# VectorE takes the rotary multiplies of a later unit between the maxima and the normalisations; GpSimd adds ahead of its shift

## The chip, the cores and the metric

The kernel runs on one core of a Trainium2 chip. The metric is the device time of one execution in microseconds (us); the time of a kernel is the median of its runs. On a core five engines run their own instruction streams side by side and wait for one another through semaphores: TensorE (PE; its weight loads are PEld), VectorE (DVE), ScalarE (ACT), GpSimd (POOL) and SyncE (SP), which here only issues DMAs.

## The reference, cut to what matters

The input is normalised to `xn`. Two branches read `xn`, and the result is `x + s * silu(ffn)`. The branch `ffn` is a routed attention with a local attention in front of it; the local attention is the part that the change touches:

```python
def local_mha(x, ln_g, ln_b, w_qkv, w_lo):       # 4 batches of 512 rows, 16 heads of 64
    qkv = layernorm(x) @ w_qkv.T
    q, k, v = heads(qkv)
    q = q * cos + rotate_half(q) * sin           # rotary multiplies, then an add
    k = k * cos + rotate_half(k) * sin
    # windows of 64 queries; each sees its own window and the one before
    sim = q_window @ k_two_windows.T * DIM_HEAD ** (-0.5)
    sim = where(allow, sim, -1e30)
    attn = softmax(sim)                          # maxima, exponentials, normalisation
    return heads_joined(attn @ v_two_windows) @ w_lo.T
```

## The kernel before, in words

The program runs in three stages: the first branch (to about 240 us), the local attention (about 240 to 480 us), the routed attention (to the end). All engines' programs are written out by hand; the order in each engine's stream is the order in the source, and semaphores tie the streams together. There is no planner.

The local attention has `NU` = 32 units, four batches of eight pairs of heads. A unit `u` passes these steps:

- PE `b_scores(u)` (L970): two mask matmuls (L976) open the unit on PE, then 32 small matmuls (L992) write the scores into PSUM banks 4 and 5. It waits until ACT has read the scores of unit `u-1` (`exp_in`) and until the turned queries and keys of its unit are in place (`qk_placed`).
- DVE `b_max(u)` (L1775): two reductions, one a head. ACT `b_exp(u, h)` (L1382): eight exponentials with their sums. DVE `b_norm(u, h)` (L1781), twice: a reciprocal of four sums, a drain, and a multiply of 128x512 numbers in SBUF by the broadcast reciprocals (L1786).
- PE `b_turn_probs(u)` (L1004), ACT `b_probs(u)` (L1395), PE `b_mix(u)` (L1018), ACT `b_mixed(u)`, PE `b_out(u)` (L1031).
- The values: PE `b_values` (L966), ACT `b_valued` (L1406), and GpSimd `shifted` (L643): two copies with drains between, which lay the values of the previous window beside the own one.

Queries and keys run through a chain of their own, in half steps `s` (two units' queries for an even `s`, their keys for an odd one): PE `b_project(s)` (L894) writes PSUM banks 0 and 1; DVE `b_rope(s)` (L1738) multiplies them by the cosines and by the sines (L1745, each 128x1024 from PSUM into `rc` and `rs` in SBUF) and signals `roped`; GpSimd `add(s)` (L628) forms difference and sum from `rc` and `rs` (L641, two instructions of 128x512, all in SBUF) and signals `rot_in`; SP `place(j, qk, a)` (L529) copies the result into `qkT` with four DMAs (L535) for `a = 0` and four for `a = 1`. The scores of units `2j` and `2j+1` need half steps `2j` and `2j+1`. `b_project(s)` waits for `roped` of `s-1`, as the PSUM banks are one buffer; `b_rope(s)` waits for the add of `s-2`, and the add for the placing of `s-2`, as `rc`, `rs` and `rot` have two buffers each.

On PE one unit is, in order: `b_scores(u)`, `b_turn_probs(u-1)`, `b_out(u-2)`, `b_mix(u-1)`, `b_values(u+1)`, `b_project(u+4)`. On ACT: `b_probs(u-1)`, `b_exp(u, 0)`, `b_exp(u, 1)`, `b_mixed(u-1)`, `b_valued(u+1)`. On DVE before the change: `b_max(u)`, `b_norm(u, 0)`, `b_norm(u, 1)`, `b_rope(u+4)`; unit 2 also has a transpose. On GpSimd before the change: `shifted(u+1)`, `add(u+4)`, and for units 0 to 3 `pick_columns(u)` (L660, eight compares), at unit 4 a DMA, for units 4 to 23 one `gather` each (L667, an indirect DMA).

Of the kernel before, what the change touches and what calls it, by code (L numbers as in the profile page):

```python
# [113 lines left out]
def build(nc, dram, out):  # L114
    ctx = ExitStack()
    with ctx:
# [352 lines left out]
        NU = B * PAIRS  # L469
# [107 lines left out]
        def _(pool):  # L577
# [50 lines left out]
            def add(s):  # L628

                k, qk = s % 2, s % 2  # L630
                pool.wait_ge(sT_in, 2 if s == 0 else B)
                pool.wait_ge(roped, s + 1)
                if s >= 2:
                    for a in range(2):
                        pool.wait_ge(qk_placed[qk][a], PLACED * (s // 2))
                for f in range(2):
                    to, a, b = rot[:, k, f, :], rc[:, k, f, :], rs[:, k, 1 - f, :]
                    if qk == 1:
                        to = to.rearrange("p (r i t) -> p i r t", r=2, t=W)
                        a, b = (v.rearrange("p (i r t) -> p i r t", r=2, t=W) for v in (a, b))  # L640
                    pool.tensor_tensor(to, a, b, (ALU.subtract, ALU.add)[f]).then_inc(rot_in, 1)  # L641

            def shifted(u):  # L643

                pool.wait_ge(vB_in, u + 1)
                if u >= 2:
                    pool.wait_ge(ax_out, 2 * (u - 1))
                pool.tensor_copy(vS[0:W, u % 2], vB[0:W, u % 2])  # L648
                pool.drain()  # L649
                pool.tensor_copy(vS[W:P, u % 2, 1:BLK], vB[W:P, u % 2, 0:BLK - 1]).then_inc(vS_in, 1)  # L650
                pool.drain()  # L651

            def pick_columns(b):

                if b == 0:
                    pool.wait_ge(qcode_in, 1)
                for j in range(BLK):
                    for g in range(G):
                        r = g * B + b
                        t = pool.tensor_scalar(OHQ[:, b * BLK + j, g * W:(g + 1) * W], iota[:, 0:W],  # L660
                                               qcode[:, j, r:r + 1], None, ALU.is_equal)
                t.then_inc(ohq_in, 1)

            def gather(g, b, k):

                at = kv_row(k + 1, g, b)
                pool.indirect_dma_start(XF[:, (1 - g) * B + b, k - 1, :], None, xrows,  # L667
                                        bass.IndirectOffsetOnAxis(ap=chosen[:, at:at + 1], axis=0)).then_inc(gathered[g * B + b], 16)
# [13 lines left out]
            add(1)  # L682
            shifted(0)
            add(2)
            add(3)
            pool.wait_ge(s_rows, 16)
            pool.wait_ge(w_in, W_W2C + 8)
            for u in range(NU):
                if u + 1 < NU:
                    shifted(u + 1)  # L690
                if u + 4 < NU:
                    add(u + 4)
                if u < B:
                    pick_columns(u)
                if u == B:
                    pool.wait_ge(xs0_in, 1)
                    pool.dma_start(k0rows, XS0.rearrange("p j b c -> p (j b c)")).then_inc(keys0_saved, 16)
                    pool.wait_ge(chosen_in, 1)
                if B <= u < B + B * KV_SETS:
                    gather(0, (u - B) // KV_SETS, 1 + (u - B) % KV_SETS)  # L700
# [857 lines left out]
        def _(dve):  # L1558
# [179 lines left out]
            def b_rope(s):  # L1738

                k = s % 2  # L1740
                dve.wait_ge(qk_out, s + 1)
                if s >= 2:
                    dve.wait_ge(rot_in, 2 * (s - 1))
                for to, table in ((rc, cos), (rs, sin)):
                    t = dve.tensor_tensor(to[:, k], ps[:, 0:2], table[:].unsqueeze(1).broadcast_to([P, 2, N]), ALU.mult)  # L1745
                t.then_inc(roped, 1)
# [28 lines left out]
            def b_max(u):  # L1775
                for h in range(2):
                    dve.wait_ge(sim_out[h], 2 * (u + 1))
                    dve.tensor_reduce(nmB[:, u % 2, BLK * h:BLK * (h + 1)], ps[:, 4 + h].rearrange("p (i n) -> p i n", n=P),  # L1778
                                      AX.X, ALU.max, negate=True).then_inc(max_in, 1)

            def b_norm(u, h):  # L1781
                at = slice(BLK * h, BLK * (h + 1))
                dve.wait_ge(exp_in, 2 * u + h + 1)
                dve.reciprocal(riB[:, at], rsB[:, u % 2, at])
                dve.drain()
                dve.tensor_tensor(pB[:, u % 2, at], pB[:, u % 2, at],  # L1786
                                  riB[:, at].unsqueeze(2).broadcast_to([P, BLK, P]), ALU.mult).then_inc(norm_in, 1)

            def keys_turned(it):

                g, b = divmod(it, B)
                dve.wait_ge(gathered[it], 16 * KV_SETS)
                if it > 0:
                    dve.wait_ge(keys_saved, 16 * it)
                dve.transpose(XS.rearrange("p j k c -> p k j c"),
                              XF[:, (1 - g) * B + b].rearrange("p k (j c) -> p k j c", c=Q)).then_inc(xs_in, 1)

            dve.wait_ge(pv_done, B)
            def picked(b):
                if b == 0:  # L1800
                    dve.wait_ge(qk_placed[1][1], PLACED * NG)
                dve.wait_ge(qsel_out, b + 1)
                dve.tensor_copy(qsel[:, :, b, :].rearrange("p g (j s) -> p g j s", s=W),
                                ps[:, b % 2, :].rearrange("p (j g s) -> p g j s", g=G, s=W)).then_inc(qsel_in, 1)

            b_rope(3)
            for u in range(NU):
                b_max(u)
                b_norm(u, 0)
                b_norm(u, 1)  # L1810
                if u == 2:
                    dve.transpose(XS0.rearrange("p j b c -> p b j c"),
                                  xhat[:, 0:NB:BLK, :].rearrange("p b (j c) -> p b j c", c=Q)).then_inc(xs0_in, 1)
                if u == NU - 2:
                    dve.wait_ge(rot_in, 2 * NU)
                    keys_turned(0)
                if u + 4 < NU:
                    b_rope(u + 4)
                elif u + 2 >= NU:
                    at = 2 * (u + 2 - NU)  # L1820
                    picked(at)
                    picked(at + 1)
# [177 lines left out]
```

## Time and profile before

| what | us |
|---|---|
| runs shown | 723.61, 722.10, 719.76; median 722.1 |
| span of the profiled execution, first to last instruction | 723.5 |
| PE / DVE / ACT / POOL busy over the span | 682.9 / 484.8 / 406.2 / 258.2 |
| L1786 DVE normalising multiply x64 | 55.1, mean 861 ns |
| L1745 DVE rotary multiply by cosines x32 | 39.0, mean 1218 ns |
| L641 POOL add x64 | 86.5, mean 1373 ns |
| L1388 ACT exponential x256 | 90.2, mean 381 ns |
| L1395 ACT copy of turned probabilities x64 | 35.3, mean 595 ns |
| L894 PE projections x128 | 60.7, mean 597 ns |

The profile gives the profiled execution by its span alone, 723.5 us; what lies around the span is not listed, and the highest of the three times, 723.61 us, is 0.1 us above it. Busy time of one engine overlaps that of the others. A line's mean mixes the instructions that ran alone with those that waited inside: where the mean lies above the shortest, the timeline shows which did.

### The profile page before, as it was taken

How to read it: one execution, taken by the hardware profiler on the slowest of the kernel's cores; microseconds unless marked ns; L12 is line 12 of the kernel's file. 1: busy time of each engine (PE TensorE's matmuls, PEld its weight loads, DVE VectorE, ACT ScalarE, POOL GpSimd, SP SyncE). 2: the span in 40 equal slices, each digit the busy share in tenths (PEclk: the TensorE clock that was granted, in tenths of full speed). 3: DMA queues.
4: the chain of work that ended last, by engine and by line, in shares of the span. 5: the costliest groups of instructions: out<-in, count | busy, mean ns of one | idle time of the engine just before them, and what ended most of it. 6: DMA issues, size and time to landing. Idle time of an engine off the chain costs nothing.

```text
span 723.5 us, 16674 instructions
## 1 busy us (share of the span) xinstructions
PE 682.9 (94%) x5792; PEld 546.4 (76%) x5792; DVE 484.8 (67%) x1041; ACT 406.2 (56%) x1488; POOL 258.2 (36%) x382
## 2 busy tenths in 40 slices
PE   4899999999999989999999999999899999999895
PEld 3677888887887666777777877788688788788674
DVE  6533333338888578877777777667778778877663
ACT  3354444442222466577667767767666766756751
POOL 2130000000000479767676767313545344333110
PEclk9999999999999999999999999999899999999999
DMA  8802000000000232233333333312656455545432
GB/s 252 323 1 65 1 0 0 0 0 0 0 0 1 59 90 60 78 90 78 95 83 86 83 84 86 86 38 74 194 175 197 154 171 168 159 143 166 132 108 67
DMA packets 66617, 65.97 MB, mean 91 GB/s; under 512 B 12368, under 2 KB 52400, under 8 KB 65904
## 3 DMA queue, kind: packets, MB, share of 16 engines
q1 hardware_dynamic: 60320, 45.90, 23.1%
q0 software_dynamic: 6224, 19.14, 7.5%
q8 instruction: 40, 0.66, 0.4%
q14 instruction: 33, 0.27, 0.1%
HBM read 29.50 MB, written 18.61 MB: 66 GB/s over the span
## 4 chain that ended last, share of the span: by engine, by line
PE 59%; POOL 10%; issue 9%; POOLq 8%; DVE 6%; ACT 4%; SPq 1%; DMA 1%; DVEq 1%; ACTq 0%
PE ps L833 10%; PE ps L845 9%; PE ps L1160 7%; PE ps L1094 6%; POOLq L649 6%; PE ps L1144 6%; PE ps L1135 6%; PE ps L820 4%; PE ps L814 4%; POOL early L641 3%; POOL stage L667 3%; ACT stage L1388 2%; POOLq L651 2%; POOL stage L648 2%; POOL early L660 2%
## 5 line engine op out<-in xcount | busy, mean ns | idle before, releaser
L1456 ACT ACTIVATE early<-ps,nmC 128x128 f32<-128x128 f32 (+1 forms) x224 | 77.7, 360 | 57.0 <-DVE nmC L1853 55.0
L641 POOL TENSOR_TENSOR early<-stage 128x512 f32<-128x512 f32 x64 | 86.5, 1373 | 54.9 <-DVE stage L1745 39.8
L1388 ACT ACTIVATE stage<-ps,nmB 128x128 f32<-128x128 f32 x256 | 90.2, 381 | 19.7 <-DVE nmB L1778 18.7
L845 PE MATMUL ps<-stage 128*128 128x128 f32 (+2 forms) x448 | 86.1, 321 | 1.2 <-DVE stage L1639 1.2
L833 PE MATMUL ps<-stage,early 128*128 128x128 f32 (+2 forms) x448 | 87.0, 323 | 0.0
L833 PEld LDWEIGHTS ps<-stage,early 128*128 128x128 f32 x448 | 65.9, 193 | 24.5 <-issue 15.5
L845 PEld LDWEIGHTS ps<-stage 128*128 128x128 f32 x448 | 65.5, 191 | 12.1 <-issue 1.9
L1634 DVE COPY stage<-ps 128x512 f32<-128x512 f32 x32 | 22.1, 692 | 70.5 <-PE ps L820 70.1
L1333 ACT ACTIVATE stage<-ps 128x512 f32<-128x512 f32 x64 | 31.4, 491 | 65.2 <-PE ps L833 65.2
L1395 ACT ACTIVATE stage<-ps 128x512 f32<-128x512 f32 x64 | 35.3, 595 | 49.7 <-PE ps L1004 49.7
L603 POOL COPY gscr<-early 128x128 f32 (+1 forms) x8 | 2.4, 295 | 169.3 <-PE ps L814 169.2
L894 PE MATMUL ps<-early 128*128 128x512 f32 x128 | 60.7, 597 | 0.3 <-DVE stage L1745 0.2
L1786 DVE TENSOR_TENSOR stage<-stage,riB 128x512 f32<-128x512 f32 x64 | 55.1, 861 | 4.8
L1094 PEld LDWEIGHTS ps<-early,G 128*128 128x128 f32 x256 | 47.3, 192 | 14.0 <-issue 5.3
L1094 PE MATMUL ps<-early,G 128*128 128x224 f32 x256 | 55.9, 362 | 1.4 <-ACT stage L1438 1.4
L1388 ACT ACTIVATION_READ_ACCUMULATOR stage<-ps,nmB 128x1 f32 x256 | 56.5, 221 | 0.0
L1850 DVE TENSOR_REDUCE nmC<-ps 128x4 f32<-128x512 f32 (+1 forms) x56 | 35.9, 640 | 28.0 <-PE ps L1135 28.0
L1160 PE MATMUL ps<-early,W2C 128*128 128x224 f32 x256 | 51.5, 355 | 1.6 <-DVE pnT L1888 0.9
L1160 PEld LDWEIGHTS ps<-early,W2C 128*128 128x128 f32 x256 | 47.3, 190 | 3.6 <-ACT early L1468 3.6
L1456 ACT ACTIVATION_READ_ACCUMULATOR early<-ps,nmC 128x1 f32 x224 | 46.0, 205 | 0.0
L1745 DVE TENSOR_TENSOR stage<-ps,cos 128x1024 f32<-128x1024 f32 x32 | 39.0, 1218 | 9.8 <-PE ps L894 8.6
L1328 ACT ACTIVATE stage<-ps 128x512 f32<-128x512 f32 x32 | 19.1, 597 | 46.6 <-PE ps L814 46.6
(217 smaller groups left out, 1492.2 us busy)
## 6 DMA issues: line engine op xcount, KB each, us to landing
early<-early SPq DMA_DIRECT2D x256, 64.0 KB, 2.0
early<-prows SPq DMA_DIRECT2D x128, 64.0 KB, 2.1
prows<-stage POOLq DMA_DIRECT2D x24, 256.0 KB, 2.6
prows<-early POOLq DMA_DIRECT2D x24, 256.0 KB, 2.6
cos<-prows SPq DMA_DIRECT2D x64, 64.0 KB, 2.3
krows<-stage POOLq DMA_DIRECT2D x8, 320.0 KB, 2.7
stage<-krows SPq DMA_DIRECT2D x32, 80.0 KB, 2.4
x<-in_x SPq DMA_DIRECT2D x4, 256.0 KB, 3.8
```

The costliest lines, as they stand in the source:

```text
L641: pool.tensor_tensor(to, a, b, (ALU.subtract, ALU.add)[f]).then_inc(rot_in, 1)
L649: pool.drain()
L833: t = pe.matmul(ps[:, 4 + s, at:at + q1 - q0], xnT[:, b, m * P:(m + 1) * P], yT[:, b % 2, q0:q1], start=True, stop=True)
L845: t = pe.matmul(ps[:, b, q0:q1], vN[:, b % 2, m, :], simA[:, b % 2, s, at:at + q1 - q0], start=False, stop=False, skip_group_check=True)
L894: t = pe.matmul(bank(f), wqk[:, qk, f, p // 2, :], xlnT[:, b, :], start=True, stop=True)
L1094: t = pe.matmul(ps[:, s % 2, i * WQ * NQ:(i + 1) * WQ * NQ], G2[:, g * H + 2 * s + i, :], qsel[:, g, b, NQ:], start=True, stop=True)
L1135: t = pe.matmul(ps[:, 5 + n % 3, hg * P:hg * P + m].rearrange("p (h c) -> p h c", c=Q), U[it % 2][:, w, 4 * hg:4 * hg + 4, :].rearrange("p ...
L1144: pe.matmul(ps[:, 2 + n % 2, :], keys_of(it, w), mixing_of(n), start=True, stop=True).then_inc(cax_out, 1)
L1160: pe.matmul(ps[:, 4, 0:WQ * NQ], W2C[:, g * H + 4 * (i % 4) + i // 4, :], axC[:, i].rearrange("p w q -> p (w q)"), start=(i == 0), stop=False)
L1388: t = act.activation(pB[:, u % 2, at, :], ps[:, 4 + h, i * P:(i + 1) * P], ACT.Exp, bias=nmB[:, u % 2, at:at + 1], accum_out=rsB[:, u % 2, ...
L1456: act.activation(pC[:, n % 2, hg, 0:m], ps[:, 5 + k, hg * P:hg * P + m], ACT.Exp, bias=nmC[:, k, hg:hg + 1], accum_out=rsC[:, k, hg:hg + 1])
L1786: dve.tensor_tensor(pB[:, u % 2, at], pB[:, u % 2, at], riB[:, at].unsqueeze(2).broadcast_to([P, BLK, P]), ALU.mult).then_inc(norm_in, 1)
```

## The change: order on VectorE and on GpSimd

On VectorE `b_rope(3)`, which stood ahead of the loop, and `b_rope(u+4)`, which stood at the end of unit `u`, become one `b_rope(u+3)` between `b_max(u)` and `b_norm(u, 0)`. On GpSimd `add(3)` leaves the place ahead of the loop, and `add(u+4)` behind the shift becomes `add(u+3)` ahead of it. Instructions, buffers and semaphores are the same in number and kind; PE, ACT and SP keep their order.

```diff
@@ gpsimd @@
             add(1)
             shifted(0)
             add(2)
-            add(3)
             pool.wait_ge(s_rows, 16)
             pool.wait_ge(w_in, W_W2C + 8)
             for u in range(NU):
+                if u + 3 < NU:
+                    add(u + 3)
                 if u + 1 < NU:
                     shifted(u + 1)
-                if u + 4 < NU:
-                    add(u + 4)
                 if u < B:
                     pick_columns(u)
@@ vector @@
-            b_rope(3)
             for u in range(NU):
                 b_max(u)
+                if u + 3 < NU:
+                    b_rope(u + 3)
                 b_norm(u, 0)
                 b_norm(u, 1)
                 if u == 2:
...
-                if u + 4 < NU:
-                    b_rope(u + 4)
-                elif u + 2 >= NU:
+                if u + 2 >= NU:
                     at = 2 * (u + 2 - NU)
                     picked(at)
                     picked(at + 1)
```

## Rows read from the trace of the kernel before

**Rows 1.** Page, part 1: busy time, share of the span, instructions, by engine.

```profile
PE 682.9 (94%) x5792; PEld 546.4 (76%) x5792; DVE 484.8 (67%) x1041; ACT 406.2 (56%) x1488; POOL 258.2 (36%) x382
```

**Rows 2.** Windows, units 7 to 27: length, then busy time by engine, clock, DMA.

```profile
303.19:453.48 150.29, 148.85 (x2016) 112.68 (x2016) 115.14 (x170) 107.67 (x434) 104.94 (x105) 1.00 0.34 84
```

**Rows 3.** Timeline, unit 12, several engines: start, length, engine, line, tiles, count, idle before.

```profile
339.35 0.40 PE L976 MATMUL ps<-windowb,identb 64*64 64x512 bf16 x2
341.73 1.28 DVE L1778 TENSOR_REDUCE nmB<-ps 128x4 f32<-128x512 f32 x2
342.45 0.37 ACT L1388 ACTIVATE stage<-ps,nmB 128x128 f32<-128x128 f32 x1
343.99 0.18 DVE L1784 RECIPROCAL riB<-rsB 128x4 f32<-128x4 f32 x1 [0.97 <-ACT stage L1388]
344.24 0.69 DVE L1786 TENSOR_TENSOR stage<-stage,riB 128x512 f32<-128x512 f32 x1
344.56 1.88 PE L894 MATMUL ps<-early 128*128 128x512 f32 x4
345.64 0.69 DVE L1786 TENSOR_TENSOR stage<-stage,riB 128x512 f32<-128x512 f32 x1
345.64 1.06 POOL L650 COPY stage<-stage 64x384 f32<-64x384 f32 x1 [1.39 <-issue]
346.37 0.40 PE L976 MATMUL ps<-windowb,identb 64*64 64x512 bf16 x2
```

**Rows 4.** Timeline, units 4 to 6: adds beside the normalising multiplies.

```profile
285.67 2.94 POOL L641 TENSOR_TENSOR early<-stage 128x512 f32<-128x512 f32 x2 [0.31 <-issue]
285.68 1.80 DVE L1786 TENSOR_TENSOR stage<-stage,riB 128x512 f32<-128x512 f32 x1
287.64 1.52 DVE L1786 TENSOR_TENSOR stage<-stage,riB 128x512 f32<-128x512 f32 x1
289.09 1.21 DVE L1745 TENSOR_TENSOR stage<-ps,cos 128x1024 f32<-128x1024 f32 x1
289.22 0.66 PE L1004 MATMUL ps<-ident,stage 128*128 128x128 f32 x4 [0.51 <-DVE stage L1786]
292.06 0.37 ACT L1388 ACTIVATE stage<-ps,nmB 128x128 f32<-128x128 f32 x1 [1.55 <-DVE nmB L1778]
293.85 2.94 POOL L641 TENSOR_TENSOR early<-stage 128x512 f32<-128x512 f32 x2 [0.31 <-issue]
295.02 0.40 PE L976 MATMUL ps<-windowb,identb 64*64 64x512 bf16 x2 [0.37 <-ACT stage L1388]
```

**Rows 5.** Timeline, first units: the multiplies of half step 3 and who follows.

```profile
251.63 0.40 PE L976 MATMUL ps<-windowb,identb 64*64 64x512 bf16 x2
251.80 1.23 DVE L1745 TENSOR_TENSOR stage<-ps,cos 128x1024 f32<-128x1024 f32 x1 [1.26 <-PE ps L894]
252.94 1.21 DVE L1745 TENSOR_TENSOR stage<-ps,sin 128x1024 f32<-128x1024 f32 x1
254.21 1.98 PE L894 MATMUL ps<-early 128*128 128x512 f32 x4 [0.20 <-DVE stage L1745]
254.28 2.49 POOL L641 TENSOR_TENSOR early<-stage 128x512 f32<-128x512 f32 x2 [0.92 <-DVE stage L1745]
257.74 0.40 PE L976 MATMUL ps<-windowb,identb 64*64 64x512 bf16 x2 [1.55 <-ACT stage L1388]
```

**Rows 6.** Timeline of SP's issues and of PE at unit 16; issues' landing times.

```profile
342.58 2.41 SPq L535 DMA_DIRECT2D early<-early  x4
DMA to landing us min/median/max: 1.9/2.0/3.8
368.47 1.10 PE L992 MATMUL ps<-early 64*64 64x128 f32 x32 [0.63 <-DMA early<-early]
```

**Rows 7.** Timeline, last units: PE opens unit 30; DVE's maxima after it.

```profile
465.68 0.40 PE L976 MATMUL ps<-windowb,identb 64*64 64x512 bf16 x2 [0.47 <-ACT stage L1388]
467.08 1.29 DVE L1778 TENSOR_REDUCE nmB<-ps 128x4 f32<-128x512 f32 x2 [0.47 <-PE ps L992]
```

## Prediction

> **What bounds the kernel now.** I read the page first: TensorE is busy in 94% of the span, VectorE in 67% [rows 1], so what the change can win is the waiting of TensorE inside the local attention. Then I followed the starts of the units on TensorE through the timeline, and took the windows of the long middle part. A unit in which TensorE never waits takes 346.37 - 339.35 = 7.02 us [rows 3]. The 21 units 7 to 27 take 150.29 us [rows 2], a mean of 7.157: all the waiting there is 150.29 - 21 x 7.02 = 2.9 us. In the slow units around 290 us the beat is 295.02 - 286.84, about 8.18, and GpSimd's adds follow each other at 293.85 - 285.67 = 8.18 [rows 4].
>
> Why these are slow is to be seen in two durations. The normalising multiply alone takes 0.69 [rows 3]; beside an add it takes 1.80 and 1.52, and the two adds take 2.94 [rows 4] against 2.49 [rows 5]. The numbers fit a lock that is handed over between instructions: the multiply issued at 285.68, 0.01 after the first add, and ended at 287.48, some 0.6 after that add's end (285.67 + 2.49 / 2 = 286.9); the two adds together took 0.45 longer for it. The rotary multiplies read PSUM, and nothing holds them up: single ones take 1.21 to 1.23 [rows 4, 5], and the page's mean over 32 is 1218 ns. So an add costs VectorE nothing under the rotary multiplies, and 1.93 us a unit (1.80 + 1.52 - 2 x 0.69) under the normalisations. Normalisations late make the next maxima late, then the exponentials, and TensorE waits 0.37 for these before it opens a unit [rows 4].
>
> **What the change moves.** Nothing is added or removed: 29 pairs of rotary multiplies, from half step 3 on, go into the place where VectorE waits for the exponentials (0.97 us in unit 12 [rows 3]), and 29 adds go ahead of the shift. The waits are the same; behind the add, which now waits for its multiplies, stand the shift and the picks or the gather on GpSimd. The shift is needed only when the next unit mixes, over 5 us later, so that wait is covered; were it not, the mixing of every unit would slip.
>
> *A unit in the new order.* Let M be the start of the maxima. The two take 1.28 [rows 3], the next instruction overlaps the end by 0.08 (289.09 against the end of the multiply at 289.16 [rows 4]): rotary multiplies at M + 1.20. They last 252.94 + 1.21 - 251.80 = 2.35 [rows 5]: end at M + 3.55. GpSimd's add starts 0.13 after such an end (254.15 to 254.28 [rows 5]): M + 3.68. VectorE's reciprocal starts 0.08 before the end, and its multiply 0.25 later (343.99 to 344.24 [rows 3]): M + 3.72. The exponentials don't hold it: they begin 0.72 after the maxima, and the first half is ready 1.54 later [rows 3], so at M + 2.26 or, behind a late copy of probabilities, near M + 3.0. So the add, which ran under the rotary multiplies, now meets the normalisations in every unit, and is first by 0.04. From there it goes as in the slow units: from the add's start to the end of the second multiply 287.64 + 1.52 - 285.67 = 3.49 [rows 4], so M + 7.17, and the next maxima at M + 7.10. That is above TensorE's 7.02: VectorE sets the beat. Were VectorE first instead, its first multiply would end at M + 4.41, the add after it, held up by 0.55 as the copy that met a multiply at the same instant (1.06 for 0.51 [rows 3]), would end near M + 5.5 and the second multiply at M + 6.1: TensorE's 7.02 would stay.
>
> On who is first, the row shows that at the same start, 345.64, VectorE's multiply kept its 0.69 and GpSimd's copy lost; at 285.67 against 285.68 GpSimd won [rows 3, 4]. The Trainium skill (SBUF — State Buffer, section Who interferes with whom) says the same as a rule that speaks against this change: an instruction of VectorE with two inputs in SBUF contends with one of GpSimd that reads SBUF, whoever issues first holds the port for the whole instruction, and one with at most one SBUF input does not contend. By that rule 0.04 us decides, and the sum below is the one with GpSimd first; by the row with the tie, where VectorE won, an error of 0.04 in my two gaps would turn it into the other.
>
> *Units 7 to 27:* 21 x 7.10 - 150.29 = **-1.2 us** (with VectorE first 21 x 7.02 - 150.29 = -2.9).
>
> *Units 0 to 6.* Unit 0 opens at 251.63 as before. Its maxima start 1.40 later (465.68 to 467.08 [rows 7]), at 253.0 and no more behind the rotary multiplies; these run 254.2 to 256.57, and TensorE's next projection, which waits for them, starts at 256.63 and not at 254.21 [rows 5]. It takes 346.37 - 344.56 = 1.81 [rows 3], so unit 1 opens at 258.44 against 257.74 [rows 5]: 0.7 lost. Then GpSimd falls behind. In units 0 to 3 it has picks beside shift and add, 8.18 a unit as in the rows with the multiplies in between [rows 4]. The first add in the loop starts at 256.70 and the fifth, of half step 7, at 256.70 + 4 x 8.18 = 289.4, ending 2.94 later at 292.4. SyncE issues the four DMAs of the first half in 2.41 us, the last of them 1.8 in, and it lands 2.0 after that [rows 6]: about 3.9 after the add, 296.3. Unit 6 would open at 258.44 + 5 x 7.02 = 293.5 and needs these keys 0.2 later: TensorE waits 2.5 us (in part at unit 4 already). Unit 7 opens at 296.3 - 0.2 + 7.02 = 303.1, against 303.19: **-0.1 us**. Bounds: without the multiplies in between, GpSimd's 8.18 becomes 7.3 (0.45 less at the add and as much at the pick), no wait is left, and this term is -2.5; with one of SyncE's late issues, as the one behind TensorE's wait of 0.63 at unit 16 [rows 6], it is +0.6.
>
> *Units 28 to 31.* The last rotary multiplies move from unit 27 into unit 28, where TensorE has no projection and the beat is the chain of scores, maxima and exponentials. With the maxima at 1.4 the second normalisation ends at 1.4 + 7.17 = 8.6 after the opening; from there to the exponentials of unit 29 it is 0.06 to the turn (289.16 to 289.22), 0.66 of it [rows 4], 0.6 of ScalarE's copy and 0.1, so 10.0; from these to the next opening 295.02 - 292.06 = 2.96 [rows 4]. Unit 30 opens 13.0 after unit 28, before 465.68 - 453.48 = 12.2 [rows 2, 7]: **+0.8 us**; with VectorE first -0.3.
>
> Sum: -1.2 - 0.1 + 0.8 = -0.5 us. What follows the stage starts that much earlier and is TensorE's own work. Against the span of 723.5 that gives 723.0; the median of the runs is 722.1, so 721.6. About 0.5%, 3.6 us, is what a measurement of this kernel tells from no change.
>
> **Rivals.**
>
> VectorE first at the lock: -2.9 - 0.1 - 0.3 = -3.3, 718.8. For it: the tie at 345.64. Against it: my 0.04, and that every time the add started earlier, by 0.01 at 285.67 and at 293.85, it won. Chance 0.25.
>
> GpSimd doesn't fall behind in units 0 to 3, because late picks meet the maxima and the rotary multiplies, which don't hold it: the term of units 0 to 6 becomes -2.5. With GpSimd first 719.2, with VectorE first 716.4. Against it: the beat of 8.18 repeats to 0.01 [rows 4]. Chance 0.10.
>
> Slower: GpSimd gets both adds in before VectorE's first multiply. Then the multiply waits until M + 3.68 + 2.49 = 6.17, ends at 6.72, the second at 7.58, and the maxima come at M + 7.51: 21 x 7.51 - 150.29 = +7.4, with +0.4 more at the end +8.5 in all: 730.6. It decides from the point where VectorE's round passes the mean of before, 7.157; each 0.1 above costs 2.1 us. Against it: VectorE got in between the two adds in the unit of rows 4. Chance 0.08.
>
> That the change does nothing where it counts, the beat staying at 7.157 because late placings and not the lock made the 2.9 us, comes out within 0.5% too and is held in the forecast: with the add's end at M + 6.6 the keys land some 2 us ahead of need in the middle units, so such waits [rows 6] should go.
>
> **How the numbers follow.** Forecast, GpSimd first, 721.6: 0.57; its own range 720 to 724. VectorE first 0.25, lighter backlog 0.10, slower 0.08. Faster by over 0.5%, below 718.5: 0.4 of the second (0.10), half of the third (0.05), 0.03 of the forecast, 0.18. Slower by over 0.5%: 0.08 and 0.03 of the forecast, 0.11. The rest, 0.71, is no change. The range goes from 718.3, which takes in VectorE first, to 724.6, which is a round of 7.20 (+0.9), a late issue of SyncE (+0.6) and 1.0 at the end; 730.6 and 716.4 stay outside.
>
> **What would show it.** Rotary multiplies directly behind the maxima; adds 0.13 behind them; normalising multiplies of 1.8 and 1.5 us in nearly all units and a beat of 7.10 on TensorE in the middle. Multiplies of 0.69 and then some 1.2, with a beat of 7.02, mean VectorE first; a first multiply of over 2.5 means the slow rival. TensorE's waits for placed keys at units 4 and 6 show the backlog; units 5 and 6 at 7.0 without them show it wrong. The prediction fails if the middle units pass 7.2 or if the routed attention, which the sum leaves as it is, takes another time.

## The result, and the profile after

The change makes the kernel slower by 0.41%: ratio 1.0041, 95% interval 1.0025 to 1.0057; the medians are 725.3 us after (20 runs, 721.31 to 732.43) and 722.6 before (20 runs). The ratio is taken over the fast runs alone (one of the 20, 732.43, counts as slow) and is not the 1.0037 of the two medians. The change is within the 0.5% that the prediction calls no change, but 3.7 us above the 721.6 of the forecast and 0.7 above the end of its range.

The busy times, from the page of after, as in [rows 1] (engine, busy us, share of the span, instructions), and its group of normalising multiplies (count | busy, mean ns of one | idle before):

```profile
PE 680.3 (94%) x5786; PEld 544.1 (75%) x5792; DVE 512.9 (71%) x1041; ACT 402.5 (56%) x1488; POOL 270.1 (37%) x382
...
L1785 DVE TENSOR_TENSOR stage<-stage,riB 128x512 f32<-128x512 f32 x64 | 88.3, 1380 | 4.8
```

VectorE is busy 28 us longer with the same instructions: these multiplies alone take 33 us more, 88.3 against 55.1 before, and the other instructions together 5 less. The timeline of after for one unit of the long middle (start, length, engine, line, tiles, count, idle before), to be held against [rows 4]:

```profile
362.43 1.28 DVE L1777 TENSOR_REDUCE nmB<-ps 128x4 f32<-128x512 f32 x2
363.63 1.21 DVE L1744 TENSOR_TENSOR stage<-ps,cos 128x1024 f32<-128x1024 f32 x1
364.76 1.21 DVE L1744 TENSOR_TENSOR stage<-ps,sin 128x1024 f32<-128x1024 f32 x1
366.10 2.95 POOL L641 TENSOR_TENSOR early<-stage 128x512 f32<-128x512 f32 x2 [0.67 <-issue]
366.12 1.79 DVE L1785 TENSOR_TENSOR stage<-stage,riB 128x512 f32<-128x512 f32 x1
368.08 1.52 DVE L1785 TENSOR_TENSOR stage<-stage,riB 128x512 f32<-128x512 f32 x1
369.52 1.27 DVE L1777 TENSOR_REDUCE nmB<-ps 128x4 f32<-128x512 f32 x2
```

The add starts 0.13 after the rotary multiplies end (364.76 + 1.21 = 365.97), the normalising multiply 0.02 after the add. The add is first, and the multiplies become 1.79 and 1.52; the next maxima come 7.09 after these.

The windows of after, in TensorE's openings of units: 0 to 7, 7 to 28 (against [rows 2]), 28 to 31, and the routed attention (stretch and length; busy time and instructions of PE, PEld, DVE, ACT, POOL; granted clock; DMA share and GB/s):

```profile
251.50:303.78 52.28, 47.75 (x619) 34.57 (x618) 39.46 (x57) 32.48 (x137) 44.78 (x62) 0.97 0.32 77
303.78:453.04 149.26, 148.86 (x2019) 112.19 (x2018) 143.26 (x167) 105.22 (x432) 111.98 (x104) 1.00 0.35 85
453.04:473.06 20.02, 18.14 (x293) 16.14 (x292) 14.81 (x23) 14.67 (x60) 8.47 (x10) 1.00 0.31 74
473.06:721.50 248.44, 229.78 (x1361) 192.49 (x1360) 177.80 (x435) 156.55 (x663) 83.81 (x160) 0.99 0.45 142
```

And the last two of these stretches of before:

```profile
453.48:472.77 19.29, 17.83 (x294) 16.18 (x293) 12.15 (x22) 15.19 (x62) 6.09 (x9) 1.00 0.31 74
472.77:723.50 250.73, 232.84 (x1361) 194.77 (x1360) 177.95 (x435) 157.18 (x663) 83.61 (x160) 0.98 0.44 140
```

The middle won 150.29 - 149.26 = 1.03 us, the last units lost 20.02 - 19.29 = 0.73. The only clock below 1.00 in the local attention is in the first stretch. It lies right behind the place where TensorE waits for the moved rotary multiplies. The timeline of PE there, against [rows 5]:

```profile
251.50 0.40 PE L975 MATMUL ps<-windowb,identb 64*64 64x512 bf16 x2
251.74 1.04 PE L991 MATMUL ps<-early 64*64 64x128 f32 x32
256.58 2.94 PE L893 MATMUL ps<-early 128*128 128x512 f32 x4 [2.70 <-DVE stage L1744]
259.44 0.64 PE L975 MATMUL ps<-windowb,identb 64*64 64x512 bf16 x2
259.87 1.54 PE L991 MATMUL ps<-early 64*64 64x128 f32 x32
```

The windows around it, with the granted clock third from the end:

```profile
251.50:256.60 5.10, 2.40 (x46) 1.97 (x45) 3.63 (x5) 2.90 (x17) 1.71 (x2) 1.00 0.33 78
256.60:259.40 2.80, 2.80 (x4) 0.80 (x4) 2.29 (x4) 0.48 (x1) 2.56 (x2) 0.66 0.42 98
259.40:260.80 1.40, 1.40 (x25) 1.17 (x28) 0.00 (x0) 0.00 (x0) 1.31 (x2) 0.50 0.06 12
260.80:267.00 6.20, 5.46 (x72) 3.81 (x64) 5.40 (x7) 4.85 (x20) 5.64 (x11) 0.99 0.36 85
```

Behind the wait of 2.70 us the clock falls to 0.50, the 1.2 GHz level of the two: the projection takes 2.94 where it took 1.98 [rows 5], the same score matmuls 1.54 where they took 1.04 one unit earlier. Unit 1 opens 259.44 - 251.50 = 7.94 after unit 0, not the 6.11 of before [rows 5], nor the 6.81 of the prediction. The Trainium skill (TensorE: Matmul & The Clock Gate, Part 1: The HAM clock gate) puts it thus: "the default state is throttled, and activity releases the throttle". The rows agree: 0.66 and 0.50 behind the wait, 0.99 again in the last of the four stretches.

**Two traces that stand the wrong way round.** The profiled executions go the other way than the medians: span 721.5 after, 723.5 before. After's took 723.42 in all, 1.9 below its median. The mean granted clock over the span, a view by core, is 0.993 in it and 0.990 in before's. But the runs listed with their clocks have a mean of 0.990 after (20 runs) and 0.994 before (29 runs taken beside a later experiment). So before's trace was a long execution and after's a short one, and their difference can't explain the medians; that is left to the experiments.

### The profile page after: what moved, and what is told of

The parts are those of the page before. It is cut to its first block, busy times and chain, and to the rows that moved or that the text cites. A ratio compares the mean times of both kernels' runs of the same rounds, so it can differ in the third digit from the quotient of the medians.

```text
span 721.5 us, 16669 instructions
## 1 busy us (share of the span) xinstructions
PE 680.3 (94%) x5786; PEld 544.1 (75%) x5792; DVE 512.9 (71%) x1041; ACT 402.5 (56%) x1488; POOL 270.1 (37%) x382
## 4 chain that ended last, share of the span: by engine, by line
PE 59%; DVE 23%; DMA 4%; ACT 3%; issue 3%; POOL 3%; SPq 2%; DVEq 1%; POOLq 1%; ACTq 0%
DVE stage L1785 9%; PE ps L844 9%; PE ps L832 9%; DVE stage L1744 7%; PE ps L1159 7%; PE ps L1093 6%; PE ps L1134 6%; PE ps L1143 6%; DVE nmB L1777 4%; PE ps L819 4%; PE ps L813 4%; PE ps L893 2%; SPq L526 1%; POOL early L641 1%; DMA RS<-RU 1%
## 5 line engine op out<-in xcount | busy, mean ns | idle before, releaser
L641 POOL TENSOR_TENSOR early<-stage 128x512 f32<-128x512 f32 x64 | 91.5, 1450 | 68.3 <-DVE stage L1744 48.7
L1785 DVE TENSOR_TENSOR stage<-stage,riB 128x512 f32<-128x512 f32 x64 | 88.3, 1380 | 4.8
L1394 ACT ACTIVATE stage<-ps 128x512 f32<-128x512 f32 x64 | 35.2, 596 | 69.5 <-PE ps L1003 69.5
L1332 ACT ACTIVATE stage<-ps 128x512 f32<-128x512 f32 x64 | 31.4, 490 | 65.2 <-PE ps L832 65.2
L1387 ACT ACTIVATION_READ_ACCUMULATOR stage<-ps,nmB 128x1 f32 x256 | 58.9, 230 | 0.0
L1777 DVE TENSOR_REDUCE nmB<-ps 128x4 f32<-128x512 f32 x64 | 40.9, 678 | 16.1 <-PE ps L991 16.1
L667 POOL DMA_INDIRECT stage<-xrows,chosen x40 | 40.6, 1014 | 20.9 <-issue 20.1
```

Source lines behind the costliest of these rows:

```text
L1387: t = act.activation(pB[:, u % 2, at, :], ps[:, 4 + h, i * P:(i + 1) * P], ACT.Exp, bias=nmB[:, u % 2, at:at + 1], accum_out=rsB[:, u % 2, ...
L1785: dve.tensor_tensor(pB[:, u % 2, at], pB[:, u % 2, at], riB[:, at].unsqueeze(2).broadcast_to([P, BLK, P]), ALU.mult).then_inc(norm_in, 1)
```

## The experiments

Two unchanged kernels, one more trace each, to see what of the stretches above repeats.

> The changed kernel once more, for a second trace. Lock theory (GpSimd's adds meet the normalising multiplies, VectorE sets the beat): units 11 to 27 again at 7.09 us, from opening of unit 0 to opening of unit 31 about 221.6 us. Hole theory (in unit 0 TensorE waits some 2.6 us for the multiplies of half step 3, and the clock granted after it falls to 0.5): the wait of over 2 us before the projection of unit 0 and a clock of 0.5 behind it are there again, and the openings of units 0 and 1 are about 7.9 apart; without a fall of the clock they are 6.9 apart.

> The kernel before once more, for a second trace. If the trace shown was typical, openings of units 0 and 31 are again 221.1 us apart, with beats of 7.5 to 8.2 in units 3 to 8 and 7.02 after. If the 2.7 us that the timed runs lost come from a kernel before that is usually better than its trace, this distance is 219 or less.

Measured: 723.18 and 722.33 us. From the opening of unit 0 to that of unit 31 after takes 221.56 and 221.95 us, before 221.14 and 220.37. After's unit 1 opens 7.59 after unit 0 here and unit 2 another 7.96; the clock behind the wait falls again:

```profile
256.70:260.80 4.10, 3.78 (x24) 1.75 (x28) 2.64 (x5) 0.84 (x3) 3.52 (x3) 0.69 0.37 86
```

The middle is 7.09 a unit again. Before's unit 1 opens at 6.11 in both, with no fall, but which of its early units are late differs from trace to trace: 7.56, 7.58, 8.18, 8.17 and 7.89 in the one, 8.12, 7.59 and, later, 8.55 in the other.

**Without the hole: half step 3 ahead of the loop, as in before.** From unit 1 on the order is after's. (The hole is here the 2.70 us in which TensorE waits in unit 0.)

```diff
             add(2)
+            add(3)
...
-                if u + 3 < NU:
+                if 0 < u < NU - 3:
                     add(u + 3)
...
+            b_rope(3)
             for u in range(NU):
                 b_max(u)
-                if u + 3 < NU:
+                if 0 < u < NU - 3:
                     b_rope(u + 3)
```

> The changed kernel with the multiplies and the add of half step 3 back ahead of the loop. Hole theory: TensorE's wait in unit 0 goes, unit 1 opens 6.1 after unit 0 and not 7.9, no fall of the clock there, and GpSimd is one add further on, so that the waits for placed keys at units 4 and 6 shrink as well; the time falls by 2 to 3 us against the changed kernel, to the time before or just under it (ratio to before 0.998 to 1.001). Lock theory alone: the beat of 7.09 stays and what is gained at the start is lost while TensorE waits later; ratio 1.003 to 1.005.

Measured: 1.0022 (0.9997 to 1.0046), median 723.32 against 721.91. Unit 1 opens at 6.10, the clock stays at 1.00, and units 0 to 31 take 219.66, 1.9 less than in after; TensorE's window where after had 0.50 to 0.66:

```profile
256.70:260.80 4.10, 2.31 (x44) 1.90 (x44) 2.98 (x6) 2.63 (x12) 2.22 (x4) 1.00 0.46 108
```

The ratio lies between what the two theories expected. By the two ratios about half of the loss hangs on the first unit's hole, though the intervals overlap.

**The lock, taken out of every unit.** GpSimd's add waits until the normalisations of the unit are done.

```diff
                 if u + 3 < NU:
+                    pool.wait_ge(norm_in, 2 * (u + 1))
                     add(u + 3)
```

> The changed kernel with one more wait: GpSimd's add of the loop waits for the second normalisation of the unit, so that the two can't meet. Lock theory: normalising multiplies of 0.69 us in the middle units, a beat of 7.02 instead of 7.09 (17 units, 1.2 us), 0.7 us less in units 28 to 30; keys land some 2 us before they are needed all the same. Together 2 us less than the changed kernel, ratio to before 1.000 to 1.002. Hole theory: the start is as in the changed kernel and the middle hardly counts, ratio 1.003 to 1.005. If the wait makes the add late for the keys, waits of TensorE at the key matmuls of even units appear.

Measured: 1.0045 (1.0021 to 1.0068). The normalising multiplies by form between 300 and 450 us, in after and in this kernel (count | busy, mean ns of one | idle before):

```profile
L1785 DVE TENSOR_TENSOR stage<-stage,riB 128x512 f32<-128x512 f32 x42 | 66.4, 1581 | 3.1
```

```profile
L1786 DVE TENSOR_TENSOR stage<-stage,riB 128x512 f32<-128x512 f32 x42 | 29.1, 693 | 3.1
```

37 us of VectorE's time are gone from the middle, and the kernel is no faster than after. The beat is 7.02, but each fourth unit takes 7.2 to 7.4 and the last opening takes 8.58, as the adds, and with them the keys, come late. The waits of PE between 250 and 480 us for placed keys (us in all, times, longest), in this kernel and then in the one with half step 3 ahead:

```profile
PE ps L992 <- DMA early<-early: 3.4, 4, 1.3
```

```profile
PE ps L992 <- DMA early<-early: 1.3, 1, 1.3
```

It has the hole too, and its clock fell there (unit 1 opens 7.41 after unit 0, unit 2 another 8.09). So the loss can be had without the lock. What the lock alone costs, this kernel doesn't tell, as the late keys take its place.

**The hole, filled with work.** After, with 12 matmuls of 128x512 zeros into a bank that nobody reads, while TensorE waits in unit 0.

```diff
+                if u == 0:
+                    for _ in range(12):
+                        pe.matmul(bank(7), identb[:], zerob[:], start=True, stop=True)
                 if u + 4 < NU:
                     b_project(u + 4)
```

> The changed kernel with twelve extra mask-sized matmuls on TensorE in unit 0, between the values and the projection, whose result nobody reads: they fill the wait for the multiplies of half step 3. Clock theory (of the 2.7 us lost in the timed runs about 1.8 are the clock that falls to half after that wait): no half clock near 258, unit 1 opens 6.9 to 7.1 after unit 0 instead of 7.6 to 7.9, the mean granted clock of the runs comes back to about 0.9935 from 0.990, and the time falls by 1.5 to 2 us against the changed kernel; ratio to before 1.001 to 1.002. Theory that the wait itself and the backlog cost it: clock of no account, the same ratio as the changed kernel, 1.004.

Measured: 1.0019 (0.9996 to 1.0042), mean clock of the runs 0.9935 against after's 0.990. PE's timeline:

```profile
252.36 0.40 PE L975 MATMUL ps<-windowb,identb 64*64 64x512 bf16 x2
254.57 2.75 PE L1079 MATMUL ps<-zerob,identb 128*128 128x512 bf16 x12
257.43 1.98 PE L893 MATMUL ps<-early 128*128 128x512 f32 x4
259.35 0.40 PE L975 MATMUL ps<-windowb,identb 64*64 64x512 bf16 x2
```

The projection takes 1.98 and not 2.94, and unit 1 opens 6.99 after unit 0 and unit 2 6.93 after that. The projection starts as late after the opening as in after, 5.07 against 5.08; the clock behind it differs. With work of no use the stretch from unit 0 to unit 31 is 221.56 - 220.58 = 0.98 us shorter in the traces. The ratio is as the clock theory expected, but its interval overlaps that of after, 1.0025 to 1.0057.

**Each engine's part alone.** VectorE's new order with GpSimd's lines as before; then the same with half step 3 ahead of the loop (before, with the one line moved).

```diff
             add(2)
+            add(3)
...
-                if u + 3 < NU:
-                    add(u + 3)
                 if u + 1 < NU:
                     shifted(u + 1)
+                if u + 4 < NU:
+                    add(u + 4)
```

> VectorE's part of the change alone; GpSimd keeps its order of before (add of half step 3 ahead of the loop, then shift, add, pick or gather). Backlog theory: each add of the first units now stands behind one pick fewer, 3.3 us, so TensorE's waits for placed keys at units 4, 6 and 8 (2.2 to 2.8 us in the changed kernel) go, while the wait in unit 0 with its fall of the clock stays and the beat of 7.09 stays; opening of unit 0 to opening of unit 31 about 219.3, ratio to before 1.000 to 1.002. If GpSimd's order is of no account: 221.8 and 1.004.

```diff
             b_rope(3)
             for u in range(NU):
                 b_max(u)
+                if 0 < u < NU - 3:
+                    b_rope(u + 3)
...
-                if u + 4 < NU:
-                    b_rope(u + 4)
-                elif u + 2 >= NU:
+                if u + 2 >= NU:
```

> The same with the multiplies of half step 3 back ahead of VectorE's loop: GpSimd wholly as before, the later multiplies between maxima and normalisations. Hole and backlog theories together: unit 1 opens 6.1 after unit 0, no half clock there, no waits at units 4 to 8, beat of 7.02 to 7.09, 20.0 from unit 28 to unit 31; opening of unit 0 to opening of unit 31 about 217, that is 3.5 to 4 us under the kernel before, ratio 0.995 to 0.997. If the loss of the change were in the beat of 7.09 itself (lock theory), ratio 1.000 or above.

Measured: 1.0048 (1.0020 to 1.0077) and 0.9993 (0.9963 to 1.0023), on the same chip. Both are above what was expected, as TensorE still waits for placed keys: units 6 and 8 take 7.93 and 8.88 in the first kernel, 8.00 and 8.88 in the second. The two differ in the place of half step 3's multiplies alone. Their windows over the same stretch, first the one with the hole:

```profile
256.70:260.80 4.10, 4.08 (x20) 1.49 (x24) 3.44 (x4) 0.53 (x2) 3.95 (x3) 0.58 0.29 68
```

```profile
256.70:260.80 4.10, 2.31 (x44) 1.90 (x44) 3.08 (x7) 2.63 (x11) 1.61 (x3) 1.00 0.49 113
```

TensorE is "busy" 4.08 with 20 matmuls at 0.58, or 2.31 with 44 at full clock. The matmuls are in part others, but a busy share has to be read with the clock beside it. The first of the two is also a second case of the loss with little of the lock; its multiplies between 300 and 450 us are half as long as after's 1581 ns:

```profile
L1786 DVE TENSOR_TENSOR stage<-stage,riB 128x512 f32<-128x512 f32 x42 | 33.4, 795 | 3.1
```

**VectorE first at the lock.** After, with a drain on GpSimd ahead of its two add instructions, to start them later than the multiply.

```diff
+                if s >= 3:
+                    pool.drain()
                 for f in range(2):
```

> The changed kernel with a drain of GpSimd ahead of each add from half step 3 on, so that the add asks for its operands some 0.1 us later. If the order of asking decides (the lock goes to whoever asks first, and the add was ahead by 0.04 us): the first normalising multiply takes 0.69, the second about 1.2, the adds 3.5 together, and the beat of the middle units falls from 7.09 to 7.02; S0 to S31 1.2 to 2 us shorter, start as in the changed kernel, ratio to before 1.002 to 1.004. If the drain costs too little, or the order does not decide, multiplies of 1.8 and 1.5 and the beat of 7.09 stay.

Measured: 1.0210 (1.0145 to 1.0275), 4 runs. From unit 4 on, where GpSimd also gathers, the drain waits for the gather. GpSimd's timeline, and the waits of PE for keys and of GpSimd between 300 and 480 us:

```profile
335.76 0.98 POOL L669 DMA_INDIRECT stage<-xrows,chosen  x1 [0.76 <-DVE stage L1746]
338.71 2.51 POOL L643 TENSOR_TENSOR early<-stage 128x512 f32<-128x512 f32 x2 [1.96 <-issue]
```

```profile
PE ps L993 <- DMA early<-early: 9.7, 10, 1.9
POOL early L643 <- issue: 41.8, 21, 3.0
```

This add starts 2.95 after the gather's record begins, and the keys come late ten times. So the drain did more than delay the add a little, and what VectorE first would be worth beside gathers is not settled. In its first units, without gathers, units 1 to 3 took 6.93, 7.02 and 7.02. It has the wait of 2.70 too, but its clock did not fall behind it (unit 1 opens 6.99 after unit 0); it fell behind the next long one, 1.79 for keys in unit 4, with 0.57 over 283 to 286.

**The hole by itself, in the kernel before.** One line moved; every other unit is as before.

```diff
-            b_rope(3)
             for u in range(NU):
                 b_max(u)
+                if u == 0:
+                    b_rope(3)
```

> The kernel before with one line moved: the multiplies of half step 3 behind the maxima of unit 0, everything else as before. Hole and clock theory: TensorE waits over 2 us ahead of the projection of unit 0, in most executions the granted clock is 0.5 for 3.4 us behind it, unit 1 opens 6.9 to 8 after unit 0 instead of 6.1, and this one line costs most of what the whole change cost: ratio 1.002 to 1.004, mean granted clock of the runs 0.990 to 0.992 against 0.994 before. If the loss of the change comes from the order in the other 28 units: no difference beyond 0.001.

Measured: 1.0060 (1.0036 to 1.0085), median 727.25 against 721.44, mean clock of the runs 0.989 against 0.994. PE's timeline and window:

```profile
251.48 0.40 PE L976 MATMUL ps<-windowb,identb 64*64 64x512 bf16 x2
256.55 3.35 PE L894 MATMUL ps<-early 128*128 128x512 f32 x4 [2.70 <-DVE stage L1745]
259.83 0.63 PE L976 MATMUL ps<-windowb,identb 64*64 64x512 bf16 x2
```

```profile
256.70:260.80 4.10, 4.10 (x28) 1.60 (x32) 4.03 (x4) 0.36 (x1) 3.97 (x4) 0.58 0.29 69
```

The same wait of 2.70, the same fall, unit 1 opens 8.35 after unit 0. This one move alone costs about what the whole change does (1.0036 to 1.0085 against 1.0025 to 1.0057), and more than expected. In the traced execution, however, the time is not lost in unit 0 alone. The windows from the opening of unit 0 to that of unit 31, and of the routed attention:

```profile
251.48:472.06 220.58, 213.31 (x2925) 163.24 (x2924) 167.55 (x246) 154.63 (x629) 154.03 (x174) 0.99 0.34 82
472.06:726.20 254.14, 235.51 (x1361) 196.59 (x1360) 177.76 (x435) 156.86 (x663) 83.66 (x160) 0.96 0.44 138
```

The local attention takes no longer than in before's two traces (221.14 and 220.37): unit 0 takes 8.35 against 6.11, and later units less than there. This execution lost its time in the routed attention, 254.14 at a clock of 0.96 against 250.73 at 0.98 in before. Why a wait near 254 us should lower the clock after 472, or whether this execution is by chance a bad one there, no run shows.

**The backlog of GpSimd.** Its 32 picks of units 0 to 3 moved to units 24 to 27; once in before, once in the variant with VectorE's order and no hole.

```diff
-                if u < B:
-                    pick_columns(u)
+                if NU - 8 <= u < NU - 4:
+                    pick_columns(u - (NU - 8))
```

> The kernel before with GpSimd's picks moved from units 0 to 3 to units 24 to 27. Backlog theory for the kernel before: the beats of 7.5 to 8.2 in units 3 to 8 (4.5 and 5.2 us over 7.02 in the two traces) come from GpSimd's picks, which push its adds onto the normalising multiplies; without them these units take 7.02 to 7.2, and the kernel gains 3 to 4 us, ratio 0.995 to 0.996. If the adds alone do it, ratio 1.000.

> VectorE's new order from unit 1 on, the multiplies of half step 3 ahead of the loop, GpSimd's order of before, and the picks in units 24 to 27. Backlog theory: of the waits of that kernel with early picks (1.0 us at unit 6, 1.9 at unit 8, 0.5 at unit 20) the first two go, beat 7.02 or 7.09 in between; opening of unit 0 to opening of unit 31 216 to 217, ratio 0.994 to 0.996. If GpSimd, now never late, waits at the lock with VectorE in every unit, a beat of 7.09 and 218, ratio 0.997 to 0.999.

Measured: 0.9966 (0.9940 to 0.9993) and 1.0067 (1.0039 to 1.0095). In before with late picks the units 2 to 27 take 7.02 each, the late ones too (unit 16 took 7.88 in before):

```profile
251.11:467.03 215.92, 211.13 (x2925) 162.40 (x2924) 163.60 (x246) 155.03 (x629) 150.84 (x174) 1.00 0.35 84
```

Units 0 to 31 are 4.5 to 5.2 us shorter than in before's traces, but the runs' median only 2.1; the traced execution lost time in the routed attention, 251.97 at a clock of 0.97. A few normalising multiplies still meet an add (shortest, median and longest in ns):

```profile
L1786 DVE TENSOR_TENSOR stage<-stage,riB x64: 692/694/1739, 256.1 to 473.1; 128x512 f32<-128x512 f32 x64
```

In the variant the expectation failed: the picks hold up the last adds, TensorE waits 4.59 for keys in unit 30 and opens unit 31 14.43 later.

```profile
461.11 0.40 PE L976 MATMUL ps<-windowb,identb 64*64 64x512 bf16 x2
466.11 1.98 PE L992 MATMUL ps<-early 64*64 64x128 f32 x32 [4.59 <-DMA early<-early]
475.54 0.40 PE L976 MATMUL ps<-windowb,identb 64*64 64x512 bf16 x2
```

**A version from these: before, with the picks two at a time behind the gathers of units 4 to 19.**

```diff
-                if u < B:
-                    pick_columns(u)
...
                     gather(0, (u - B) // KV_SETS, 1 + (u - B) % KV_SETS)
+                if B <= u < B + 16:
+                    pick_two(u - B)
```

> The kernel before with GpSimd's 32 picks spread, two in each of the units 4 to 19, behind the gather, where GpSimd otherwise waits at a drain for the gather to end. Backlog theory: all units at 7.02 as with the late picks, and no late end (unit 30 at 7.1 instead of 8.4): opening of unit 0 to opening of unit 31 about 214.7, some 6 us under the kernel before and 1.2 under the late picks; ratio 0.993 to 0.996. If the picks don't fit beside the gather, GpSimd's adds come later than before and TensorE waits for placed keys at even units from unit 6 on; ratio 0.998 or more.

Measured: 0.9941 (0.9917 to 0.9965), median 717.72 against 722.03; faster than both kernels. The units take 217.75 together, not the 214.7 expected:

```profile
251.29:469.04 217.75, 211.79 (x2925) 163.45 (x2924) 171.63 (x246) 155.26 (x629) 153.67 (x174) 1.00 0.35 84
```

To unit 10 the beat is 7.02, then 7.02 to 7.47. The time is nonetheless lower than with the late picks, so a part of its gain lies outside these units. In the traces it is in the routed attention: 246.06 at a clock of 1.00 here, 251.97 at 0.97 there.

## Why the prediction was right or wrong

**The unit in the new order: right.** M + 1.20, + 3.55, + 3.68 and + 3.72 were predicted for rotary multiplies, their end, the add and the multiply; the unit above has 1.20, 3.54, 3.67 and 3.69. The second multiply ends 7.17 after the maxima begin, as said, and the beat is 7.09 against 7.10. GpSimd is first, by 0.02 where 0.04 was predicted. The Trainium skill's rule (SBUF — State Buffer, section Who interferes with whom), that the order of issue decides which of two contending instructions blocks the other, agrees: 1.79 and 1.52 for the multiplies that start behind the add, 0.69 without an add [rows 3].

**Units 7 to 27: right in this pair of traces,** -1.0 where -1.2 was predicted; the rest is mostly unit 8 with 7.64, where TensorE still waits for keys. In the second pair it is 148.79 - 151.37 = -2.6, as before had other late units there.

**Units 28 to 31: right,** +0.73 against +0.8.

**Units 0 to 6: the failed step.** It had two parts. The backlog came as told: the add of half step 7 starts at 290.40 (predicted 289.4), and units 4, 6 and 8 take 7.25, 8.35 and 7.64, together 2.2 over 7.02, where 2.5 was predicted for units 4 and 6. PE's timeline of after, unit 6:

```profile
295.43 0.40 PE L975 MATMUL ps<-windowb,identb 64*64 64x512 bf16 x2
296.94 1.10 PE L991 MATMUL ps<-early 64*64 64x128 f32 x32 [1.09 <-DMA early<-early]
```

The other part was the sentence "so unit 1 opens at 258.44 against 257.74: 0.7 lost". The 2.4 us later start of the projection was seen, but it was priced as a delay only, with the projection's 1.81 after it as in every other unit. Behind the wait the clock fell: units 0 and 1 took 7.94 and 7.62 in the one trace, 7.59 and 7.96 in the other. Units 0 to 6 took 52.28 against 51.56, +0.7 where -0.1 was predicted, and in the second pair of traces 53.13 against 49.85, +3.3. That the place of half step 3's multiplies costs the time is shown by two pairs that differ in it alone: moved in, before goes from 1 to 1.0060; left out, VectorE's order goes from 1.0048 to 0.9993 (these two intervals touch). That the clock behind the wait carries a part of it is supported and not settled: with the wait filled, after goes from 1.0041 to 1.0019, and the intervals overlap.

The sum has no term for the clock at all: it takes the routed attention as it is, while that stage takes 246.06 to 254.14 us in the traces of these kernels, at 1.00 to 0.96 of the clock. The clock of the runs tells a part of the size. Over the 20 runs of after the fit of time on mean clock is 5.5 us for 0.01, with 721.31 at 0.997 and 732.43 at 0.982; over the 29 runs of before it is 5.6. The mean clocks differ by 0.0043 (0.9900 and 0.9943), worth 2.4 of the 3.9 us between the median of after and the 721.44 of those 29 runs. At equal clock the two fits leave 1.5 us (720.2 and 718.7 at full clock); the 0.7 of the delay and the 0.7 of the last units would make that up, but the middle won 1.0, so what it consists of is not shown. The fall seen in the trace is 0.34 x 2.80 + 0.50 x 1.40 = 1.65 us of clock in 721.5, or 0.0023, about half of the 0.0043. Where the rest falls in the longer runs of after is open: both traced ones were shorter than its median, and their routed attention (248.44 and 247.40) is no longer than before's (250.73 and 247.39).

**The baseline: a step that the sum rested on.** The prediction took the window of before's trace, 150.29, as what before always takes, and set its span of 723.5 beside the median of 722.1 as if that execution were a usual one. Every kernel whose own time is known has 1.8 to 2.0 us around its span, so before's traced execution took some 725.3, 2.7 above its median. The second trace had other late units. That before's typical local attention is about 1 us shorter than in its traces would fit the variant without the hole (219.11 in these units, 0.9993 in time); this is argued, not shown.

**The rivals.** GpSimd with both adds first did not come: VectorE got in between in the middle units. The lighter backlog did not come. VectorE first did not happen at the lock, and its price stays open with the gathers. Two variants have a beat of 7.02 in nearly all units and no hole, at 0.9993 (VectorE's order) and 0.9966 (before with late picks); they differ from it in other things as well. The loss came by none of the rivals: how the 2.7 us between the medians divide over the clock, the delay and the rest stays open.

GpSimd's order may have a small part of its own: without the hole, VectorE's order alone is 0.9993 and with GpSimd's 1.0022, with overlapping intervals. Each add then has one pick more ahead of it in the first units; that this is the cause is not shown.

## What to carry to other kernels

When a move makes TensorE wait, once, for longer than it did in that stage, don't price that wait by its length alone: look for rows of the same kernel with a granted clock below 1.00 and at what stood ahead of them. Before had such rows in its routed attention, a wait of 2.90 us and the window behind it:

```profile
511.30 2.05 PE L1144 MATMUL ps<-early,stage 128*128 128x512 f32 x2 [2.90 <-ACT early L1468]
511.30:516.50 5.20, 5.20 (x12) 3.19 (x13) 3.15 (x11) 2.89 (x14) 2.89 (x5) 0.50 0.86 258
```

Read the first and the last turn of a loop by themselves when work is moved within it; here the beat of the middle came out within 0.01 us, and the move in the first unit decided. And before subtracting windows, set the traced execution's clock against those of the runs, since a few us lie between two executions of the same program.

## What the runs showed of the hardware

One wait of 2.70 us of TensorE brought the clock to half in 5 of the 6 traces that have it with nothing in its place (after twice, the add that waits, VectorE's part alone, the hole in before); the sixth is the one with drains, where it fell behind a later wait of 1.79. In none of the eight traces without it, or with it filled by twelve matmuls of zeros (2.75 us), did it fall there. In one of these eight it fell at the other end of the stage, behind the wait of 4.59 above: the 32 score matmuls took 1.98 there, where they take 1.10 behind a wait of 0.63 [rows 6].

With a drain on GpSimd behind an indirect DMA, the add behind it started 2.66 to 4.02 us after that DMA's record began, in all 20 units that follow a gather (most of the `issue` waits of 41.8 us above). Without it, in after, GpSimd went on 1.11 us after: 296.25 to 297.36.

```profile
296.25 1.04 POOL L667 DMA_INDIRECT stage<-xrows,chosen  x1 [0.30 <-issue]
297.36 2.50 POOL L641 TENSOR_TENSOR early<-stage 128x512 f32<-128x512 f32 x2
```

A normalising multiply that started 0.02 us behind the add took 1.79 us, 1.1 more than without an add (0.69).
